# Which engine makes the half-precision parts of the attention's exponentials at eleven of its steps

### Which function is being tuned?

```python
h = tok(x, ...)                                   # gated 3x3 taps: 16 x 3136 x 64
h = concatenate([cls_tok, h], axis=1)             # 16 x 3137 x 64
h = h + attn(layernorm(h))
h = h + ffn(layernorm(h), ...)                    # 8 experts, one for each token

def attn(inputs):
    scores = einsum('bnd,bmd->bnm', inputs, inputs) / sqrt(64)
    weights = softmax(scores, axis=-1)
    return einsum('bnm,bmd->bnd', weights, inputs)
```

### What was edited?

Steps 6 to 15 lose their second exponential except at 9 and 13 (the rule `g % 4 == 1`), so VectorE makes eight more casts in each image. At steps 2, 5, 8, 11, 14, 90, 93 and 96 GpSimd instead of VectorE makes the subtraction. Both consumers of a low part (TensorE, and ScalarE, which refills `e32`) wait on the counter of the engine that made it. In GpSimd's program the first five stand before the image's scatter of records, and the last three between the last two groups of rows that it writes to the output.

```diff
@@ -88,12 +88,22 @@
 
 
     def twice(g):
-        return g < 16 or g % 4 == 1
+        return g < 6 or g % 4 == 1
+
+    POOL_SPLITS = (2, 5, 8, 11, 14, 90, 93, 96)
+
+    def pool_splits(g):
+        return sum(k < g for k in POOL_SPLITS)
+
+    def vector_splits(g):
+        return g - pool_splits(g)
 
     def casts(g):
         return sum(not twice(k) for k in range(g))
 
     CASTS = casts(STEPS)
+    PS = pool_splits(STEPS)
+    VS = vector_splits(STEPS)
 
 
 
@@ -542,9 +553,22 @@
                 pool.wait_ge(s_scat, (b + 1) * (16 * NT))
                 pool.sem_inc(s_free, 1)
 
-            def scatter_pair(i, p):
+            def splits(b, steps):
+                base = b * STEPS
+                for g in steps:
+                    if not twice(g):
+                        pool.wait_ge(s_eh, b * CASTS + casts(g + 1))
+                    pool.wait_ge(s_exp, base + (g + 1))
+                    pool.wait_ge(s_pv, FROM + base + max(g - HR + 1, 0))
+                    settle(pool)
+                    nc.gpsimd.tensor_tensor(el[:, g % HR, :], e32[:, g % ER, :], eh[:, g % HR, :],
+                                            ALU.subtract).then_inc(s_elp, 1)
+
+            def scatter_pair(i, p, late=False):
 
                 for r in range(2):
+                    if r and late:
+                        splits(i, POOL_SPLITS[5:])
                     pool.wait_ge(f_o, FROM2 + i * 4 + (2 * p + r + 1))
                     settle(pool)
                     for t in range(GT):
@@ -559,12 +583,14 @@
 
                 pool.wait_ge(s_base, FROM + i * 32)
                 scatter_pair(i, 0)
-                scatter_pair(i, 1)
-
+                scatter_pair(i, 1, i < B)
+
+            splits(0, POOL_SPLITS[:5])
             for b in range(0, B - 1):
                 next_image(b)
                 scatter_results(b)
                 record_low(b)
+                splits(b + 1, POOL_SPLITS[:5])
                 scatter_image(b)
             scatter_results(B - 1)
             record_low(B - 1)
@@ -734,7 +760,10 @@
                         if m == 0:
 
                             pe.wait_ge(s_cev, FROM + b * NU + u)
-                        pe.wait_ge(s_el, FROM + base + (k + 1))
+                        if k in POOL_SPLITS:
+                            pe.wait_ge(s_elp, b * PS + pool_splits(k + 1))
+                        else:
+                            pe.wait_ge(s_el, b * VS + vector_splits(k + 1))
                         for part in (eh, el):
                             for dst, off, n in halves(4):
                                 last = nc.tensor.matmul(dst, v3[:, m, 0:2 * D], part[:, k % HR, off:off + n],
@@ -1007,7 +1036,12 @@
                         act.wait_ge(s_pv, FROM + base + max(g - HR + 1, 0))
                         nc.scalar.activation(eh[:, g % HR, :], pair(2 * (g % 2)), ACT.Exp, scale=float(D) ** -0.5)
 
-                    act.wait_ge(s_el, FROM + base + max(g - ER + 1, 0))
+                    if b or g >= ER:
+                        k = g - ER
+                        if k in POOL_SPLITS:
+                            act.wait_ge(s_elp, b * PS + pool_splits(k + 1))
+                        else:
+                            act.wait_ge(s_el, b * VS + vector_splits(max(k + 1, 0)))
                     nc.scalar.activation(e32[:, g % ER, :], pair(2 * (g % 2)), ACT.Exp, scale=float(D) ** -0.5,
                                          accum_out=rs[:, m, u:u + 1]).then_inc(s_exp, 1)
                     if g in LATE_TURN:
@@ -1062,7 +1096,7 @@
             def over(v, n, k=None):
                 return v.unsqueeze(2).broadcast_to([P, k or v.shape[1], n])
 
-            for start, v in ((s_slot, FROM), (s_el, FROM), (s_ej, FROM2), (f_o, FROM2)):
+            for start, v in ((s_slot, FROM), (s_ej, FROM2), (f_o, FROM2)):
                 dve.sem_inc(start, v)
 
 
@@ -1428,8 +1462,9 @@
                     if not twice(g):
                         nc.vector.tensor_copy(eh[:, g % HR, :], e32[:, g % ER, :]).then_inc(s_eh, 1)
                         dve.wait_ge(s_eh, b * CASTS + casts(g + 1))
-                    nc.vector.tensor_tensor(el[:, g % HR, :], e32[:, g % ER, :], eh[:, g % HR, :],
-                                            ALU.subtract).then_inc(s_el, 1)
+                    if g not in POOL_SPLITS:
+                        nc.vector.tensor_tensor(el[:, g % HR, :], e32[:, g % ER, :], eh[:, g % HR, :],
+                                                ALU.subtract).then_inc(s_el, 1)
                     if g == 1:
                         low_parts(b, 1)
                     if 2 <= g < 6:
```

More of the change, by code:

```diff
@@ L342, in vit_block_kernel @@
         s_el = sem("exp_low_ready")
+        s_elp = sem("exp_low_ready_from_pool")
         s_pv = sem("exp_parts_used")
```

### What did one profiled run look like?

One profiled execution on the slowest core, in us unless ns is written; L12 is line 12 of the kernel. 1 busy time (PEld: TensorE's weight loads), 2 busy tenths in 40 slices (PEclk: granted clock), 3 DMA queues, 4 the chain that ended last, 5 costly groups with the idle time before them and its releaser, 6 DMA issues.

```text
span 4234.8 us, 76027 instructions
## 1 busy us (share of the span) xinstructions
PE 3804.9 (90%) x26064; PEld 2277.8 (54%) x26064; DVE 3471.1 (82%) x5739; ACT 2912.1 (69%) x5917; POOL 1320.9 (31%) x1072
## 2 busy tenths in 40 slices
PE   5998989989898998989999898998989899898974
PEld 1655646556464655646455464655646465564653
DVE  5888979798897878979788897979879788897972
ACT  3867758586785867768586785857768586775842
POOL 1022415233151422405242141523405142241426
PEclk9999999999999999999999999999999999999986
DMA  5110303012030300302021030200203021020001
GB/s 96 24 24 11 55 16 61 23 34 49 6 64 16 60 24 15 61 10 55 20 38 37 5 56 14 54 20 11 53 9 54 14 43 26 4 51 14 19 22 30
DMA packets 175287, 137.65 MB, mean 33 GB/s; under 512 B 78463, under 2 KB 153675, under 8 KB 174920
## 3 DMA queue, kind: packets, MB, share of 16 engines
q0 software_dynamic: 44560, 79.86, 10.7%
q1 hardware_dynamic: 129830, 52.75, 5.1%
q10 hardware_dynamic: 530, 0.18, 0.0%
HBM read 91.45 MB, written 60.40 MB: 36 GB/s over the span
## 4 chain that ended last, share of the span: by engine, by line
PE 56%; DVE 25%; ACT 9%; issue 8%; POOL 1%; DMA 1%; DVEq 0%; POOLq 0%; ACTq 0%
PE ps L740 17%; PE ps L712 15%; DVE att L1431 6%; PE ps L589 5%; DVE att L1429 4%; PE ps L603 4%; PE ps L689 4%; PE ps L677 3%; ACT att L1011 2%; DVE flat L1163 2%; PE ps L769 2%; PE ps L618 2%; ACT th L903 2%; ACT att L1008 2%; PE ps L797 2%
## 5 line engine op out<-in xcount | busy, mean ns | idle before, releaser
L1431 DVE TENSOR_TENSOR att<-att 128x785 f16<-128x785 f32 x1600 | 1552.1, 977 | 151.7 <-ACT att L1011 89.0
L1011 ACT ACTIVATE att<-ps 128x785 f32<-128x785 f32 x1600 | 1328.7, 832 | 171.1 <-PE ps L712 125.7
L740 PE MATMUL ps<-att,v 128*128 128x393 f16 (+1 forms) x6400 | 1340.3, 332 | 67.5 <-DVE att L1431 33.4
L712 PE MATMUL ps<-kA 128*128 128x393 f16 (+1 forms) x3200 | 1058.8, 331 | 26.1 <-ACT att L1011 19.2
L712 PE MATMUL ps<-kB,kA 128*128 128x393 f16 (+1 forms) x3200 | 1057.6, 330 | 0.0
L551 POOL DMA_INDIRECT out_dram<-fo,fidx x560 | 679.4, 1213 | 1093.6 <-DVE fo L1477 841.3
L740 PEld LDWEIGHTS ps<-att,v 128*128 128x128 f16 x6400 | 601.8, 98 | 578.0 <-DVE att L1431 92.8
L539 POOL DMA_INDIRECT expert_records<-rec,slot x400 | 485.9, 1215 | 1212.0 <-DVE slot L1334 1095.0
L1429 DVE CAST att<-att 128x785 f16<-128x785 f32 x1008 | 590.9, 586 | 94.3 <-ACT att L1011 53.3
L1008 ACT ACTIVATE att<-ps 128x785 f16<-128x785 f32 x592 | 493.7, 834 | 141.0 <-PE ps L712 133.3
L903 ACT ACTIVATE th<-ps,b2c 128x784 f32<-128x784 f32 x320 | 286.8, 912 | 267.9 <-PE ps L604 146.1
(11 more groups left out here) (190 smaller groups left out, 3646.1 us busy)
## 6 DMA issues: line engine op xcount, KB each, us to landing
frec<-expert_records SPq DMA_DIRECT2D x70, 528.0 KB, 3.8
xpa<-in_x_dram POOLq DMA_DIRECT2D x32, 784.0 KB
xpb<-in_x_dram POOLq DMA_DIRECT2D x32, 784.0 KB
out_dram<-rec SPq DMA_DIRECT2D x16, 768.0 KB
out_dram<-fo,fidx POOLq DMA_INDIRECT x560
expert_records<-rec,slot POOLq DMA_INDIRECT x400
expert_records<-fillrec POOLq DMA_DIRECT2D x1, 2112.0 KB, 15.4
att<-in_L_ffn_w_dram SPq DMA_DIRECT2D x2, 512.0 KB
```

Of the source, the lines that this page charges most:

```text
L712: last = nc.tensor.matmul(dst, kA[:, P * m:P * m + P], keys[:, u * UQ + off:u * UQ + off + n], start=keys is kA, stop=keys is kB)
L740: last = nc.tensor.matmul(dst, v3[:, m, 0:2 * D], part[:, k % HR, off:off + n], start=m == 0 and part is eh, stop=m == NT - 1 and part is el)
L1011: nc.scalar.activation(e32[:, g % ER, :], pair(2 * (g % 2)), ACT.Exp, scale=float(D) ** -0.5, accum_out=rs[:, m, u:u + 1]).then_inc(s_exp, 1)
L1431: nc.vector.tensor_tensor(el[:, g % HR, :], e32[:, g % ER, :], eh[:, g % HR, :], ALU.subtract).then_inc(s_el, 1)
```

### How long did it take before?

| | us |
|---|---|
| median of 3 runs | 4240.88 (4240.38 to 4243.77) |
| the profiled execution: its time, its span | 4236.56, 4234.8 |
| TensorE (PE) busy | 3804.9, 90% of the span |
| VectorE (DVE) busy | 3471.1, 82% |
| ScalarE (ACT) busy | 2912.1, 69% |
| GpSimd (POOL) busy | 1320.9, 31% |

### What did the forecast say?

In steps 6 to 15 the limit was to pass from ScalarE (18.60 us) to TensorE (15.70); 2.2 us gained an image, 35 us over 16, with nothing from the late stretch, gave 4206 us, 8 chances in 10 between 4178 and 4240.

### Faster or slower?

The kernel now needs 1.7% more time.

| | us |
|---|---|
| before, median of 4 runs | 4240.63 (4239.01 to 4243.77) |
| after, median of 4 runs | 4311.05 (4310.06 to 4315.98) |
| ratio after / before | 1.0169, 95% interval 1.0154 to 1.0184 |
| span of the profiled executions | 4234.8 before, 4308.6 after |

The kernel became 70 us slower, where 35 us faster was forecast. The change touches thirteen steps and not the eleven of the title: eight get a new cast, eight get GpSimd's subtraction, and steps 8, 11 and 14 get both. The attention from which the rows before were taken, called the second image's above, is that of the third of the 16 images (the first begins its exponentials at 97 us, the second at 351 us, this one at 603.4 us).

What follows compares the result with a forecast made beforehand.

Steps and rivals of the forecast that it cites:

- ScalarE loses 6.7 us of work an image in steps 6 to 15: Steps 6 to 15: dropping eight second exponentials of 0.834 us takes ScalarE from 18.60 us busy to about 11.9.
- TensorE then becomes the limit, and 2.2 us an image are gained, 35 us in all: Steps 6 to 15: TensorE's 15.70 us bound the stretch; at most 2.9 us gained, 2.2 counted, 35 over 16 images.
- The three late subtractions gain nothing, since TensorE is full there: Steps 91 to 99: TensorE is busy 16.00 of 16.00 us, so freeing VectorE (15.19 us) was given no gain.
- GpSimd's subtraction takes 1.6 us and comes in time: Handed-over steps: about 1.6 us for 785 elements; cast and subtraction need 2.2 of some 3 us, so TensorE seldom waits.
- It ends slower if GpSimd and VectorE hold each other up, about 4270 us: At 128 handed-over steps low parts come about 0.5 us late: 64 us lost against 35 gained; chance of slower 0.13.

### Why was the prediction wrong?

The main cause is that GpSimd's subtraction and most of VectorE's instructions exclude each other, and the forecast's sum had no term for this. With GpSimd cut down to one column of 785 in every image but the first, and all else as changed, the kernel took 4231.98 us; the whole change took 4311.05. That is 79 us for 120 subtractions, and VectorE's same 5739 instructions were busy 3433.9 us in the first and 3555.5 in the second, 121.6 us more. When GpSimd made, behind its one column, a subtraction of that size that no low part depended on, the time was 4339.25 us, while TensorE's product waited no longer for GpSimd than without it (4.7 us against 4.6): nobody has to wait for GpSimd's result to lose this time. How much of the 79 us is due to late low parts besides is open; in the whole change TensorE's product did wait 49.4 us for GpSimd.

Point by point:

- **ScalarE loses 6.7 us of work an image in steps 6 to 15.** Right in its direction, but mis-sized. The second exponentials fell from 493.7 to 383.8 us over all images, 6.9 us an image, yet ScalarE's whole busy time fell from 2912.1 to 2841.7 us, 4.4 us an image, and in these steps it was busy for 13.7 us where the forecast had 11.9. Neighbouring exponentials overlap: two of 0.83 and 0.84 us began 0.70 us apart before (616.19 and 616.89 us), so a sum of their durations counts some time twice.
- **TensorE then becomes the limit, and 2.2 us an image are gained, 35 us in all.** This step failed even without GpSimd. It compared busy sums, and left out an order: VectorE's normalizing of an image's last tokens ends in the low part of the values (what is left of the tokens behind their f16 part), for which TensorE waits at step 9, and the new casts of steps 6 and 7 stand ahead of it on VectorE. With the eight casts, and all subtractions left to VectorE, the kernel took 4263.58 us, 23 us slower than before; in the third image TensorE waited 3.4 us for that low part (1.5 before), and ScalarE waited 1.35 us at step 19 for a subtraction of VectorE, where steps 16 to 19 lost another 1.7 us an image. With the casts, and GpSimd's subtractions cut to one column, 8 us were gained and not 35: VectorE began that low part 17.45 us after step 0, as before, and the exponentials' lead of 1.94 us over the kernel before at step 8 shrank to 1.02 at step 10 and 0.45 at step 19. Steps 6 to 15 took 18.14 us there against 18.40, with TensorE busy for 15.95, ScalarE for 13.69 and VectorE for 13.08. That the order is what costs the gain is read from these traces; no run moved the low part ahead of the casts.
- **The three late subtractions gain nothing, since TensorE is full there.** Right as far as a gain goes: with them nearly free, TensorE was still busy 15.94 of 16 us. But they could lose. With GpSimd's eight subtractions, and ScalarE's second exponentials kept as before, the kernel took 4276.36 us, and 2 of the 3 us that an image lost there were lost between steps 92 and 95, where VectorE's finishing multiplication stood still behind GpSimd (2.17 us in place of 0.68). In the whole change VectorE was busy 16.79 of 17.60 us there, and TensorE 16.06.
- **GpSimd's subtraction takes 1.6 us and comes in time.** Right only where it ran undisturbed: 1.57 us at the least, but 1.88 in the mean, as it waits in turn for VectorE's instruction to end. It was scaled from an instruction beside which VectorE was idle in 12 of 16 cases. It did not come in time either, since TensorE's product waited 49.4 us for it; but the loss comes without that wait too, as the subtraction that nobody used showed.
- **It ends slower if GpSimd and VectorE hold each other up, about 4270 us.** This named the cause, and was priced and weighed too low. It counted 0.5 us for each of 128 subtractions as late low parts; measured is 1.0 us of lengthened VectorE work for each of the 120 that were cut short (121.6 / 120), 79 us of it in the end time, and a gain of 8 us, not 35, to set against it. It got a chance of 0.13.

The Trainium skill's page "Perfetto Trace Analysis", section "Optimizing Scalar/DVE Operations", warns that moving work between VectorE and GpSimd might not help, because they share a read port. The runs agree, and put a number on it: with GpSimd's subtractions as the only change, relieving VectorE of 128 of 0.98 us left its busy time where it was (3467.0 us against 3471.1).

### What carries over to other kernels?

Before work is moved from VectorE to GpSimd, count GpSimd's whole running time as time in which, as here, VectorE can run little else, and look in the trace at what VectorE would do just then; a cheap test is an instruction of that size on GpSimd whose result nobody uses. When an engine is relieved, the next limit is not read from busy sums alone: follow the first result that the newly loaded engine owes to another, and see what now stands ahead of it in its order.

### What did the runs show that was not expected?

A VectorE instruction of 9 numbers a partition can be delayed as long as one of 785: 0.17 us became 1.53, and a subtraction of 0.98 us became 2.02. It is the number of such meetings that costs, not the size of what VectorE does. And a wait of TensorE can cost more than its length: after it had stood still for 3.55 us ahead of the transposes of step 9, the granted clock of that stretch of the kernel after was 0.75, and TensorE was busy 3.61 of 6.70 us, as the second of these rows shows (ahead of the wait, around it, behind it).

```profile
622.00:630.00 8.00, 7.54 (x44) 3.95 (x41) 6.99 (x18) 5.45 (x11) 1.57 (x1) 0.97 0.00 0
630.00:636.70 6.70, 3.61 (x24) 2.68 (x25) 4.46 (x6) 4.83 (x8) 2.34 (x1) 0.75 0.00 0
636.70:645.00 8.30, 8.30 (x53) 4.87 (x51) 6.11 (x11) 6.42 (x15) 1.69 (x1) 1.00 0.01 2
```

The sixteen transposes took 1.89 us there, and 1.07 us in the kernel whose GpSimd subtracts one column only, where TensorE had waited 2.19 us. The length of the wait alone does not settle it: with the eight casts and no subtraction on GpSimd TensorE waited 3.43 us at the same place of the same image, the clock granted in steps 6 to 15 stayed at 1.00, and the sixteen transposes took 1.07 us.
